# Mixing scratch of their own, three shared side banks, and the causal mask of the query scores by TensorE

### Which function is being tuned?

```python
def _layernorm(x, axis=-1, eps=1e-05):
    m = jnp.mean(x, axis=axis, keepdims=True)
    v = jnp.var(x, axis=axis, keepdims=True)
    return (x - m) / jnp.sqrt(v + eps)
...
# _L0_ffn_ref: router of three layers, top 2 of 8 experts, 80 slots an expert
h = jax.nn.relu(x @ rW1 + rb1)
h = jax.nn.relu(h @ rW2 + rb2)
scales = jax.nn.softmax(h @ rW3 + rb3, axis=-1)
...
# _L0_attn_ref (_L1_attn_ref is plain attention with biases and a mask of chunks of 64)
attn = jnp.einsum('bhql,bkl->bhqk', q_lat, c_kv) / sqrt(hs)
causal = jnp.tril(jnp.ones((T, T), dtype=bool))
attn = jnp.where(causal[None, None], attn, -jnp.inf)
attn = jax.nn.softmax(attn, axis=-1)
...
# _L1_ffn_ref, called the mixing here
x_prev = jnp.concatenate([jnp.zeros((B, 1, C), x.dtype), x[:, :-1, :]], axis=1)
xr = mu_r * x + (1.0 - mu_r) * x_prev
xk = mu_k * x + (1.0 - mu_k) * x_prev
r = jax.nn.sigmoid(jnp.einsum('btc,dc->btd', xr, W_r))
k = jnp.einsum('btc,dc->btd', xk, W_k)
k_act = jnp.square(jax.nn.relu(k))
out = r * jnp.einsum('btc,dc->btd', k_act, W_v)
...
# reference, x is 8 x 512 x 128
x = x + 0.5 * _L0_ffn_ref(_layernorm(x, axis=-1), ...)
x = x + _L0_attn_ref(_layernorm(x, axis=-1), ...)
x = x + 0.5 * _L0_ffn_ref(_layernorm(x, axis=-1), ...)
x = x + 0.5 * _L1_ffn_ref(_layernorm(x, axis=-1), ...)
x = x + _L1_attn_ref(_layernorm(x, axis=-1), ...)
x = x + 0.5 * _L1_ffn_ref(_layernorm(x, axis=-1), ...)
return x
```

### Which lines change?

Mask: each query tile's matmul stays open, and a second matmul adds the 128x128 mask, through the identity in bfloat16, to the tile's last 128 columns; VectorE then takes a plain maximum over the tile. `PLAIN_FROM` is 0, so this holds for all 256 heads and adds 1024 matmuls. Banks: every side step takes whichever of the three side banks closed first in the order of the plan. Mixings: two of the last mixings get scratch in `work`, `rh1` and `rh2` or the other `dispt`, and the last mixings are laid at ticks that follow from when their attention is ready.

```diff
@@ -190,8 +190,17 @@
         qres = xn[2][:, :, :].rearrange("p t c -> p (t c)")
-        xdiff, xk, xr, kact, rtan = ([d[:, i, :] for d in dispt] for i in range(SC))
-        rv = xdiff
+
+        def scratch(r, s):
+
+            if r == (0, 1):
+                at = dispt[1] if s == 0 else work[:, :].rearrange("p (i t) -> p i t", i=SC)
+            elif r == (BACK + 2, 1):
+                return [rh1[:, i, :] for i in range(NC)] + [rh2[:, 0, :]]
+            else:
+                at = dispt[s]
+            return [at[:, i, :] for i in range(SC)]
+
         kres = cols(xt[PAIR])
@@ -405,6 +414,7 @@
         UNITS = HEADS // UNIT
+        PLAIN_FROM = 0
         FULL = NB * UNIT
@@ -457,6 +467,7 @@
         PARTS_LAST = NT - 1
+        FOREVER = 10 ** 6
@@ -612,28 +623,27 @@
             last_tick = until(2 * m)
-            middle = last_tick - 22 if m > 1 else -1
+            middle = {1: -1, 7: last_tick - 20}.get(m, last_tick - 22)
             mixed = m in (3, 5, 6, 7)
-            leading = {5: last_mixing(0, 0, PAIR), 6: last_mixing(0, 1, 1), 7: last_mixing(BACK + 2, 0, PAIR)}.get(m, [])
-            at = first_tick
-            if leading:
-                at = first_tick + (5 if m != 6 else 0)
-                lay(at, at + 4, leading)
-                if m in (5, 6):
-                    ticks[at + 5, 1].append(("fill", BACK + 4 + m - 5))
+            if m == 5:
+                lay(ready(6) + 2, ready(6) + 6, last_mixing(0, 0, PAIR))
+                ticks[ready(6) + 7, 1].append(("fill", BACK + 4))
+                lay(ready(7) + 3, ready(7) + 7, last_mixing(0, 1, PAIR))
+                ticks[ready(7) + 8, 1].append(("fill", BACK + 5))
+            if m == 7:
+                lay(middle + 2, middle + 9, last_mixing(BACK + 2, 0, 0))
+                lay(ready(11) + 2, ready(11) + 8, last_mixing(BACK + 2, 1, 0))
             early = experts_norm(m + 1, 0) if m + 1 < len(EXPERTS_OF) and m != 5 else []
-            start = first_tick if not leading else at + 4
-            lay(start, middle, (choice(m, 0) if m > 1 else []) + dispatch(m, 0) + interleave(turned(m, 0), early))
-            lay(first_tick if m != 6 else at + 7, middle, (experts_norm(m, 1) if m in (1, 6) else []) + router(m, 1))
+            lay(first_tick, middle, (choice(m, 0) if m > 1 else []) + dispatch(m, 0) + interleave(turned(m, 0), early))
+            lay(first_tick, middle, (experts_norm(m, 1) if m in (1, 6) else []) + router(m, 1))
             lay(middle + 1, last_tick, joined(m) + (mixings(EXPERTS_OF[m], 0) if mixed else []))
             first_tick = last_tick + 1
-        lay(first_tick, first_tick + 6, last_mixing(BACK + 2, 1, 1))
         for a in range(12, INSTANCES):
-            lay(max(ready(a) + 1, first_tick + 7), min(ready(a) + NH - 1, LAST), last_mixing(batch_of(a) - a % PAIR, a % PAIR, a % PAIR))
+            lay(max(ready(a) + 1, first_tick + 2), min(ready(a) + NH - 1, LAST), last_mixing(batch_of(a) - a % PAIR, a % PAIR, a % PAIR))
@@ -690,19 +700,20 @@
-        fills = []
+        ROOMS = 3
+        nth, count = {}, [0] * ROOMS
+        closed, at = [-1] * ROOMS, 0
         for _, _, steps in plan:
             for step in steps:
-                if step[0] in FILLS and (step[0] not in PARTS or step[-1] == 0):
-                    fills.append(whole(step))
-        nth, count = {}, [0, 0]
-        for step in fills:
-            if aside(step):
-                nth[step] = 2, count[1]
-                count[1] += 1
-            else:
-                nth[step] = count[0] % 2, count[0] // 2
-                count[0] += 1
+                if step[0] not in FILLS:
+                    continue
+                at += 1
+                if whole(step) not in nth:
+                    i = min(range(ROOMS), key=lambda i: closed[i])
+                    nth[whole(step)] = i, count[i]
+                    count[i] += 1
+                i = nth[whole(step)][0]
+                closed[i] = at if step[0] not in PARTS or step[-1] == PARTS[step[0]] - 1 else FOREVER
         A0, B0, S0, PV = 0, 2, 4, 7
...
...
@@ -1199,21 +1211,25 @@
                         d = mixed_in[r, s]
+                        xdiff, xk, xr, _, _ = scratch(r, s)
+                        if (r, s) == ((0, 1), 1):
+                            dve.wait_ge(*full("dt", 5, 1, SC - 1))
                         dve.wait_ge(*took("turn", d, ("mixing", *r, s)))
-                        link(dve.tensor_tensor(xdiff[s], xt[d][:, 1:1 + T], xt[d][:, 0:T], ALU.subtract))
-                        for dst, col in ((xk[s], COL_MK), (xr[s], COL_MR)):
-                            dve.scalar_tensor_tensor(dst, xdiff[s], bias[:, col:col + 1], xt[d][:, 0:T],
+                        link(dve.tensor_tensor(xdiff, xt[d][:, 1:1 + T], xt[d][:, 0:T], ALU.subtract))
+                        for dst, col in ((xk, COL_MK), (xr, COL_MR)):
+                            dve.scalar_tensor_tensor(dst, xdiff, bias[:, col:col + 1], xt[d][:, 0:T],
                                                      ALU.mult, ALU.add).then_inc(mix[s], 1)
                         i = r[0] + s
+                        rv, rtan = scratch(r, s)[0], scratch(r, s)[4]
                         dve.wait_ge(*took("cr", r, s))
                         dve.wait_ge(*full("cv", r, s))
-                        dve.scalar_tensor_tensor(rv[s], rtan[s], 1.0, bank(room("cv", r, s)), ALU.add,
+                        dve.scalar_tensor_tensor(rv, rtan, 1.0, bank(room("cv", r, s)), ALU.add,
                                                  ALU.mult).then_inc(taken[nth["cv", r, s][0]], 1)
                         dve.wait_ge(*took("cv", r, s))
-                        last = dve.scalar_tensor_tensor(flat(x_of(i)), rv[s], 0.25, flat(x_of(i)), ALU.mult, ALU.add)
+                        last = dve.scalar_tensor_tensor(flat(x_of(i)), rv, 0.25, flat(x_of(i)), ALU.mult, ALU.add)
                         if r[1]:
@@ -1243,6 +1259,9 @@
                             v = bank(query_bank(k, b), at, at + size)
+                            if k >= PLAIN_FROM:
+                                ins = dve.tensor_reduce(qmax[:, u % 2, j, qt:qt + 1], v, AX.X, ALU.max)
+                                continue
                             ins = dve.tensor_tensor_reduce(out=v, in0=v, in1=mask[:, T - size:T], scale=1.0, scalar=LOWEST,
...
@@ -1441,7 +1460,9 @@
                             ins = mm(bank(query_bank(k, b), at, at + size), qrep[0:ROWS_S, r, h, qt * P:(qt + 1) * P],
-                                     krep[0:ROWS_S, r, h, 0:size])
+                                     krep[0:ROWS_S, r, h, 0:size], True, k < PLAIN_FROM)
+                            if k >= PLAIN_FROM:
+                                ins = mm(bank(A0 + f % 2, at + size - P, at + size), ident_b[:, :], mask[:, T - P:T], False, True)
                         ins.then_inc(sq_mm, 1)
```

More of the change, by code:

```diff
@@ L712, in macaron @@
         x_parked = {i: sem(f"x_parked_{i}") for i in PARKED}
-        filled = sem_ring("filled", 3)
-        taken = sem_ring("taken", 3)
+        filled = sem_ring("filled", ROOMS)
+        taken = sem_ring("taken", ROOMS)
         dve_chain = sem("dve_chain")
@@ L993, in mix_keys @@
                         act.wait_ge(*full("ck", r, s))
-                        act.activation(kact[s], bank(room("ck", r, s)), ACT.Relu).then_inc(taken[nth["ck", r, s][0]], 1)
+                        kact = scratch(r, s)[3]
+                        act.activation(kact, bank(room("ck", r, s)), ACT.Relu).then_inc(taken[nth["ck", r, s][0]], 1)
                         act.wait_ge(*took("ck", r, s))
-                        act.activation(kact[s], kact[s], ACT.Square).then_inc(ck_sq[s], 1)
+                        act.activation(kact, kact, ACT.Square).then_inc(ck_sq[s], 1)
                     def mix_gates(r, s):
                         act.wait_ge(*full("cr", r, s))
-                        act.activation(rtan[s], bank(room("cr", r, s)), ACT.Tanh, scale=0.5).then_inc(taken[nth["cr", r, s][0]], 1)
+                        act.activation(scratch(r, s)[4], bank(room("cr", r, s)), ACT.Tanh, scale=0.5).then_inc(taken[nth["cr", r, s][0]], 1)
                     def turned_y(a):
@@ L1423, in mix_keys @@
                         pe.wait_ge(mix[s], 2 * mixings_before[r, s] + 1)
-                        by_channels(("ck", r, s), wk_t[:, :], xk[s])
+                        by_channels(("ck", r, s), wk_t[:, :], scratch(r, s)[1])
                     def mix_gates(r, s):
                         pe.wait_ge(mix[s], 2 * mixings_before[r, s] + 2)
-                        by_tokens(("cr", r, s), xr[s], wr_t[:, :])
+                        by_tokens(("cr", r, s), scratch(r, s)[2], wr_t[:, :])
                     def mix_values(r, s):
                         pe.wait_ge(ck_sq[s], mixings_before[r, s] + 1)
-                        by_tokens(("cv", r, s), kact[s], wv_t[:, :])
+                        by_tokens(("cv", r, s), scratch(r, s)[3], wv_t[:, :])
                     def by_query(k, b):
```

### What did one profiled run look like?

One profiled execution on the slowest core, in us unless ns is written; L12 is line 12 of the kernel. 1 busy time (PEld: TensorE's weight loads), 2 busy tenths in 40 slices (PEclk: granted clock), 3 DMA queues, 4 the chain that ended last, 5 costly groups with the idle time before them and its releaser, 6 DMA issues.

```text
span 1567.3 us, 26204 instructions
## 1 busy us (share of the span) xinstructions
PE 1366.8 (87%) x8584; PEld 816.4 (52%) x8584; DVE 948.5 (61%) x3624; ACT 737.8 (47%) x1555; POOL 485.5 (31%) x1187
## 2 busy tenths in 40 slices
PE   2978799999999999999998899688998899787885
PEld 1456346744585466545764565334764457443332
DVE  5052356566676667765766655845667666878662
ACT  1323135455554554554653554434545345555553
POOL 1011023233434433333432322422333233344331
PEclk9989899999999999999999999899999989888888
DMA  6000100010111011110211010110111101111100
GB/s 201 1 0 11 70 22 16 32 47 36 37 48 62 35 48 41 42 49 32 69 38 55 23 46 28 40 44 17 42 42 38 37 31 42 36 66 59 54 23 7
DMA packets 45067, 65.38 MB, mean 42 GB/s; under 512 B 7123, under 2 KB 33030, under 8 KB 44934
## 3 DMA queue, kind: packets, MB, share of 16 engines
q1 hardware_dynamic: 38390, 57.42, 10.5%
q10 hardware_dynamic: 6544, 6.31, 1.4%
HBM read 47.20 MB, written 15.73 MB: 40 GB/s over the span
## 4 chain that ended last, share of the span: by engine, by line
PE 70%; DVE 16%; ACT 5%; issue 3%; DMA 2%; SPq 1%; POOL 0%; ACTq 0%; POOLq 0%; DVEq 0%
PE ps L1280 65%; DVE ps L1246 5%; ACT rh L933 3%; PE ps L1362 2%; PE ps L1293 1%; DMA krep<-kparts 1%; DVE work L1155 1%; DVE xn L1094 1%; PE ps L1487 1%; DVE stats L1074 1%; DVE qmax L1246 1%; ACT prob L1012 1%; DVE work L1142 1%; DVE mv L1077 1%; DVE dispt L1205 1%
## 5 line engine op out<-in xcount | busy, mean ns | idle before, releaser
L1246 DVE CUSTOM_DVE_ANT_0 ps<-ps,mask 128x512 f32<-128x512 f32 (+3 forms) x1024 | 489.8, 507 | 370.9 <-PE ps L1280 367.8
L1012 ACT ACTIVATE prob<-ps 128x384 f32<-128x384 f32 (+1 forms) x768 | 398.1, 525 | 315.3 <-PE ps L1280 305.0
L892 POOL TENSOR_SCALAR_AFFINE_SELECT prob<-prob 128x128 f32<-128x128 f32 (+1 forms) x768 | 280.1, 369 | 745.2 <-ACT prob L1012 742.6
L1280 PE MATMUL ps<-krep,qrep 96*128 96x512 bf16 (+3 forms) x1024 | 275.0, 310 | 49.0 <-DVE qmax L1246 41.6
L1280 PE MATMUL ps<-qrep,krep 99*128 99x512 bf16 (+3 forms) x1024 | 273.0, 308 | 3.6 <-ACT prob L1012 2.9
L1280 PE MATMUL ps<-rh,rw_sb 128*128 128x512 f32 x600 | 257.7, 601 | 18.2 <-ACT rh L933 17.5
L1280 PEld LDWEIGHTS ps<-krep,qrep 96*128 96x128 bf16 x1024 | 96.8, 100 | 226.0 <-issue 119.0
L1280 PE MATMUL ps<-prob,vaug 128*9 128x512 f32 (+3 forms) x2048 | 163.7, 464 | 0.0
L1246 DVE DVE_READ_ACCUMULATOR2_ANT qmax<- 128x1 f32 x1024 | 143.4, 140 | 0.0
L933 ACT ACTIVATE rh<-ps,bias 128x512 f32<-128x512 f32 x120 | 82.4, 687 | 115.4 <-PE ps L1280 114.7
L1280 PEld LDWEIGHTS ps<-rh,rw_sb 128*128 128x128 f32 x600 | 86.5, 173 | 77.8 <-ACT rh L933 37.1
(11 more groups left out here) (162 smaller groups left out, 1593.6 us busy)
## 6 DMA issues: line engine op xcount, KB each, us to landing
qrep<-qparts SPq DMA_DIRECT2D x192, 96.0 KB
krep<-kparts SPq DMA_DIRECT2D x192, 96.0 KB
qparts<-qparts SPq DMA_DIRECT2D x16, 384.0 KB, 2.5
kparts<-kparts SPq DMA_DIRECT2D x16, 384.0 KB, 2.5
ew_sb<-L_ffn_eW ACTq DMA_DIRECT2D x1, 2048.0 KB, 13.3
x<-L_attn_x SPq DMA_DIRECT2D x8, 256.0 KB, 4.3
out<-x SPq DMA_DIRECT2D x8, 256.0 KB, 4.7
rw_sb<-L_ffn_rW ACTq DMA_DIRECT2D x1, 1024.0 KB, 5.9
```

What stands on the lines that cost most here:

```text
L892: pool.affine_select(out=v, in_=v, compare_op=ALU.is_ge, fill=0.0, base=0, pattern=blocks_of + [[1, P]], channel_multiplier=-1).then_inc(c ...
L1012: act.activation(prob[:, k % PRING, PROB_AT[b]:PROB_TO[b]], bank(key_bank(k, b), 0, width(b)), ACT.Exp).then_inc(ex, 1)
L1246: ins = dve.tensor_tensor_reduce(out=v, in0=v, in1=mask[:, T - size:T], scale=1.0, scalar=LOWEST, op0=ALU.add, op1=ALU.max, accum_out=qmax ...
L1280: return pe.matmul(o, left, right, start=start, stop=stop, skip_group_check=True)
```

### What were the times without the change?

| | value |
|---|---|
| time, median of 3 runs | 1571.63 us (1564.41 to 1572.33) |
| profiled execution: its time / its span | 1569.17 us / 1567.3 us |
| mean granted clock of TensorE | 0.952 |
| busy: PE / DVE / ACT / POOL | 87% / 61% / 47% / 31% |
| chain that ended last: PE / DVE / ACT / issue | 70% / 16% / 5% / 3% |

### Did it help?

The edit saved 2.9% of the run time.

| | before | after |
|---|---|---|
| time, median | 1568.53 us (1564.41 to 1572.33, 4 runs) | 1523.07 us (1521.92 to 1523.78, 4 runs) |
| ratio to before | | 0.971 (95% interval 0.9678 to 0.9742) |
| profiled execution: its time / its span | 1569.17 / 1567.3 us | 1523.78 / 1521.8 us |
| mean granted clock of TensorE | 0.952 | 0.964 |

What follows compares the result with a forecast made beforehand. The prediction took TensorE to bound the kernel through its middle, but not late. Its terms, 59 - 25 - 25 - 18 - 10 = -19 us, gave 1553 us, with a range of 1522 to 1590 us.

Steps and rivals of the forecast that it cites:

- the step that failed: Side banks given out freely: 25 us counted back, from TensorE's 30.6 us wait for the router's ReLU.
- the router's single bank: Router's steps share one bank, which the prediction gave as the reason for TensorE's 30.6 us wait for the ReLU.
- The mask's terms: Mask moved to TensorE: 59 us added there; 25 us back from the maxima, 18 us from VectorE's other results.
- 59 us for the 1024 matmuls: TensorE's added time for the mask matmuls of 128 columns, at an estimated 58 ns each.
- the wait for the maxima: TensorE waits 41.6 us for VectorE's masked maxima; 25 us of it was counted back.
- VectorE's other results: Late stretches, where VectorE is on the path: its other results come earlier, 18 us saved.
- 58 was assumed: Estimated ns per mask matmul on TensorE: 51 ns for 128 more columns, with the weight load mostly hidden.
- no free place: Middle of the kernel: TensorE is busy 191.67 of 200 us, so none of the 59 us fits free there.
- the 90 assumed: VectorE time saved by dropping the accumulator reads, in us: 80 to 100 ns a tile, the column pass staying.
- a fuller end: Last mixings moving out of the end, where both engines are loaded: 10 us saved.

### Why the time fell by more than predicted

The side banks are the main cause: with the old rule alone put back (two banks in turn, one for the router) the kernel took 1567.34 us, against 1523.07 us with the shared banks. The prediction counted 25 us for them and they gave 44 us; this is the step that failed. It read the price of the router's single bank from PE's wait for the router's ReLU in the matmuls' rows, 30.6 us, and took most of that. But the end of a matmul is modelled, and the start of a stall can lie under the "busy" of the matmul before. With the same 9608 matmuls, 24.4 us of the banks' gain came out of PE's idle time and 19.2 us out of its "busy" time. The weight loads' rows put the wait at 66.7 us before, which is too much, since a weight load can wait while the matmul before it runs. The nearest figure was the ReLU's share of the chain that ended last: 2.7% of the span before, which is 42 us. The Trainium skill, Perfetto Trace Analysis, in "Identifying the Most-Contended Engine", says that matmul busy share is a poor measure of how near a kernel is to its limit, and gives pipelining as the reason. The 19.2 us of stall booked as busy agree that it misleads. The same page, in "Matmuls", has independent groups rotate through different PSUM banks so that emptying one overlaps the next. The 44 us agree: they are what this kernel lost by binding its steps to one or two of three banks.

The mean granted clock of TensorE rose too, from 0.952 to 0.964, but it is not the cause: with the old rule for the banks it was 0.966, and the time was that of the kernel before.

The prediction gave the router's single bank as the reason. That is half of it. With only the router held to one bank the kernel took 1564.09 us, and its weight loads waited 49.8 us for the ReLU. With the router free and the other side steps held to two banks it took 1567.28 us; the ReLU's wait was 4.6 us, but 24.1 us of waits for the experts' and the dispatch's results had come in. The gain belongs to the pool of three for all steps.

The mask's terms were wrong on both sides, and the two errors partly cancelled, which is luck. The prediction had 59 us for the 1024 matmuls against 43 us back (25 us from the wait for the maxima, 18 us from VectorE's other results), so a loss of 16 us. Measured, with the mask back on VectorE alone the kernel took 1496.17 us, 27 us faster than with the change as a whole. With the mask matmuls kept and the masked maximum put back beside them it took 1529.99 us. So the matmuls cost 34 us, 25 less than forecast, and the plain maxima give back about 7, 36 less than forecast. The matmuls took 48 ns each of PE's busy time, where 58 was assumed, and 14 us of the 49 fell into idle time, where the prediction saw no free place. As for the maxima, VectorE's busy time fell by 44.5 us, about half of the 90 assumed. The plain operations take 467.8 us where the masked ones took 491.0, so 23 us come from them; only the other 21 us come from the reads, which added up to 144.5 us but had mostly overlapped other operations. And little of what was saved lay on the path: PE's wait for the maxima is 34.2 us, against 40.4 us with the masked ones beside the same matmuls. The Trainium skill, VectorE: DVE Perf Modes, in its perf-mode tier table, gives a plain reduction one mode only, the single rate. That the plain maximum of 512 columns takes 688 ns and the masked one 697 ns is in line with it.

The new scratch and ticks of the last mixings were forecast at 10 us, from a fuller end. With the old scratch and ticks the kernel took 1541.4 us, so the new ones are worth 18 us, and much of it came earlier: from 800 to 1200 us TensorE was busy for 378.87 us with them and 368.04 us without.

The forecast terms, with banks 25, mixings 10 and a mask loss of 16 us, sum to 19 us; the measured ones, 44, 18 and 27, to 35 us. The whole change gave 45 us. Each measured term is what a part does beside the other two, and these don't add up to the whole: the parts are worth 10 us more, or the mask costs less, where another part is missing. Without the shared banks, for one, the mask and the mixings together left the time where it was (a ratio of 0.9987 to the kernel before), where 18 less 27 would be a loss of 9 us. Which pair makes the difference wasn't tried.

### What carries over to other kernels?

Don't price a stall of TensorE by the idle time of its matmuls. For the router's ReLU, in the kernel with the old rule for the banks, the matmuls' rows had 23.0 us, the weight loads' rows 52.5 us, and the chain that ended last 39 us; sharing the banks was worth 44 us. Where side steps share few PSUM banks, try giving every bank to every step early on, here by which closed first in program order: holding either group to banks of its own lost 41 and 44 of the 44 us. A mask moved to a full engine is a loss even at 48 ns a piece, when little of what it saves on the other engine lies on the path, here about 7 of 44.5 us. And a bundle that is faster as a whole can hold a part that is slower, here by 27 us.

### What was not expected of the hardware?

A plain maximum over PSUM is not faster a column than the custom add and maximum: from 128 to 512 columns the first goes from 279 to 688 ns (1.07 ns a column) and the second from 330 to 697 ns (0.96 ns a column).

Short stalls of TensorE show in part as busy time of matmuls: 19.2 of 43.6 us between two kernels with the same 9608 matmuls, one with the shared banks and one with the old rule, whose weight loads waited 83 times for the router's ReLU, 52.5 us in all.
